# Stores from 86 partitions, issued as two transfers of 80 and 6 partitions

**Profile.** One profiled execution on the slowest core, in us unless ns is written; L12 is line 12 of the kernel. 1 busy time (PEld: TensorE's weight loads), 2 busy tenths in 40 slices (PEclk: granted clock), 3 DMA queues, 4 the chain that ended last, 5 costly groups with the idle time before them and its releaser, 6 DMA issues. The chain is left out here.

```text
span 1966.5 us, 37336 instructions
## 1 busy us (share of the span) xinstructions
PE 1409.2 (72%) x13394; PEld 1162.8 (59%) x13394; DVE 1010.2 (51%) x3367; ACT 630.8 (32%) x1586; POOL 677.4 (34%) x645
## 2 busy tenths in 40 slices
PE   0787869929788883645865259999840588888884
PEld 0785647717677762535745136777740587777772
DVE  8824443374233333522399736777157555555553
ACT  0112321103233330103676336666030333322221
POOL 4700000024476764204500112110110767667661
PEclk9999979955799995777988679999755899999996
DMA  1000010020699983422155685453012089999995
GB/s 47 2 18 6 0 41 20 16 102 0 228 296 289 304 247 84 113 84 59 47 244 245 242 260 189 142 173 99 1 50 103 34 282 295 299 281 286 281 281 146
DMA packets 144407, 291.80 MB, mean 148 GB/s; under 512 B 28088, under 2 KB 113796, under 8 KB 141716
## 3 DMA queue, kind: packets, MB, share of 16 engines
q1 hardware_dynamic: 104852, 243.75, 35.7%
q0 software_dynamic: 39424, 46.31, 11.6%
HBM read 209.85 MB, written 80.05 MB: 147 GB/s over the span
## 5 line engine op out<-in xcount | busy, mean ns | idle before, releaser
L1314 POOL DMA_INDIRECT moe_sum<-ex_y,moe_idcols x160 | 254.1, 1588 | 129.1 <-ACT ex_y L1394 81.8
L1343 PE MATMUL ex_pg<-ex_xT,ex_w 128*128 128x128 f32 x1280 | 182.2, 286 | 33.0 <-DMA ex_w<-in_m_w 17.8
L1800 PE MATMUL bi_ps<-bi_pos,bi_spread 64*32 64x128 f32 x4128 | 141.1, 292 | 89.9 <-ACT bi_spread L1810 46.5
L1306 POOL DMA_INDIRECT ex_xg<-moe_rows,moe_idcols x160 | 159.9, 999 | 104.1 <-POOLq L102 42.4
L1343 PEld LDWEIGHTS ex_pg<-ex_xT,ex_w 128*128 128x128 f32 x1280 | 158.5, 195 | 55.8 <-ACT ex_xT L1377 25.7
L1800 PEld LDWEIGHTS bi_ps<-bi_pos,bi_spread 64*32 64x32 f32 x4128 | 120.9, 116 | 110.2 <-ACT bi_spread L1810 56.8
L1394 ACT ACTIVATE ex_y<-ex_py,moe_wcols 128x256 f32<-128x256 f32 x160 | 75.8, 474 | 314.0 <-DMA moe_sum<-ex_y,moe_idcols 260.3
L1343 PE MATMUL ex_pl<-ex_xT,ex_w 128*128 128x128 f32 x1280 | 171.1, 277 | 0.0
L1352 PE MATMUL ex_py<-ex_w,ex_mid 128*128 128x256 f32 x640 | 164.8, 380 | 1.0 <-DVE ex_mid L1441 0.6
L1343 PEld LDWEIGHTS ex_pl<-ex_xT,ex_w 128*128 128x128 f32 x1280 | 158.0, 194 | 0.0
L2229 ACT ACTIVATE a_pr<-a_sc,a_nm 128x257 f32<-128x257 f32 x256 | 115.5, 500 | 100.6 <-DVE a_nm L2185 100.5
(11 more groups left out here) (364 smaller groups left out, 2766.5 us busy)
## 6 DMA issues: line engine op xcount, KB each, us to landing
ex_w<-in_m_w SPq DMA_DIRECT2D x160, 771.0 KB, 6.2
a_bt<-attn_bias SPq DMA_DIRECT2D x64, 516.0 KB, 6.0
attn_bias<-bi_T SPq DMA_DIRECT2D x14, 2322.0 KB, 8.1
moe_sum<-rt_zero SPq DMA_DIRECT2D x4, 2304.0 KB, 9.6
pj_yg<-moe_sum POOLq DMA_DIRECT2D x16, 258.0 KB
out_yg<-moe_sum SPq DMA_DIRECT2D x16, 256.0 KB, 4.0
ex_xg<-moe_rows,moe_idcols POOLq DMA_INDIRECT x160, 5.5
moe_sum<-ex_y,moe_idcols POOLq DMA_INDIRECT x160, 6.4
```

Of the source, the lines that this page charges most:

```text
L1306: nc.gpsimd.indirect_dma_start(xg[t % R][:], None, m.table, bass.IndirectOffsetOnAxis(idcols[:, t:t + 1], 0)).then_inc(x_in[t % R], 16)
L1314: nc.gpsimd.indirect_dma_start(m.sums[t % 2], bass.IndirectOffsetOnAxis(idcols[:, t:t + 1], 0), y[t % R][:], None, compute_op=ALU.add).the ...
L1343: last = nc.tensor.matmul(banks[q][:, 0, f * P:(f + 1) * P], up(r, c, f0 + f), xT[q][:, c], start=c == 0, stop=c == KC - 1)
L1800: last = nc.tensor.matmul(ps[s % 4][g * MB:(g + 1) * MB, i // 3, (i % 3) * NBK:(i % 3 + 1) * NBK], spread[s % 2][rw, c, i], pos[rw, table, ...
```

**Old kernel.**

- time, median of 3 runs (lowest, highest): 1970.43 us (1966.73, 1972.61)
- the profiled execution: its time, its span: 1968.49 us, 1966.5 us
- busy: PE, DVE, ACT, POOL: 72%, 51%, 32%, 34% of the span
- DMA over the span: 291.80 MB, mean 148 GB/s
- q1, the queue of these stores: 104852 packets, 243.75 MB, 35.7% of 16 engines' span
- projection phase: first load issued, next phase's first load issued: 747.80 us, 895.58 us
- expert input phase, first layer: first load issued, next phase's first load issued: 273.76 us, 400.03 us

**Reference program.**

```python
h = _L0_tok_ref(..., x, 256)
h = jnp.concatenate([jnp.broadcast_to(cls_tok, (h.shape[0], 1, h.shape[2])), h], axis=1)
h = h + _L0_attn_ref(_layernorm(h, axis=-1), ...)
h = h + _L0_ffn_ref(_layernorm(h, axis=-1), ...)      # 15 experts, 3 per token, and a shared one
h = h + _L1_attn_ref(_layernorm(h, axis=-1), ...)     # 16 heads, relative positions
h = h + _L1_ffn_ref(_layernorm(h, axis=-1), ...)      # 32 experts, 4 per token
```

```python
q = _split_heads(hidden_states @ Wq + bq, b, s)
k = _split_heads(hidden_states @ Wk + bk, b, s)
v = _split_heads(hidden_states @ Wv + bv, b, s)
```

**Change tried.** A function gives the two slices 0:80 and 80:86 of the partitions. Each of the three stores from 86 partitions (the rows in the expert input phase; h and v in the projection) is issued as two transfers, one for each slice, and the counts that are waited for rise accordingly. The bytes, the rows and their order are the same; the stores of q and k, and the loads into 86 partitions, stay as they were.

```diff
+def row_parts(p=TS):
+
+    cut = p // 16 * 16
+    return (slice(0, cut), slice(cut, p))
...
-                    sp.dma_start(m.rows[bass.ds(b * IT, IT)].rearrange("t p d -> p t d"), xn[q][:]).then_inc(stored[q], 16)
+                    for part in row_parts():
+                        sp.dma_start(m.rows[bass.ds(b * IT, IT), part].rearrange("t p d -> p t d"), xn[q][part]).then_inc(stored[q], 16)
...
-                    sp.dma_start(a.h[bass.ds(b, 1)].rearrange("o (u p) d -> p (o u) d", p=TS), h[:, bass.ds(b * IT, IT)]).then_inc(h_out, 16)
+                    for part in row_parts():
+                        sp.dma_start(a.h[bass.ds(b, 1)].rearrange("o (u p) d -> p (o u) d", p=TS)[part],
+                                     h[part, bass.ds(b * IT, IT)]).then_inc(h_out, 16)
...
-                    sp.dma_start(a.v[bass.ds(b, 1)].rearrange("o (u p) d -> p (o u) d", p=TS),
-                                 v[q][:].rearrange("p u h d -> p u (h d)")).then_inc(stored[q], 16)
+                    for part in row_parts():
+                        sp.dma_start(a.v[bass.ds(b, 1)].rearrange("o (u p) d -> p (o u) d", p=TS)[part],
+                                     v[q][part].rearrange("p u h d -> p u (h d)")).then_inc(stored[q], 16)
...
-                free(dve, stored[q], (b - q) * 24)
+                free(dve, stored[q], (b - q) * 32)
...
-                free(act, stored[q], (b - q) * 24)
+                free(act, stored[q], (b - q) * 32)
```

More of the change, by code:

```diff
@@ L790, in _ @@
                     sp.wait_ge(xn_ready, b + 1)
-                    sp.dma_start(m.rows[bass.ds(b * IT, IT)].rearrange("t p d -> p t d"), xn[q][:]).then_inc(stored[q], 16)
+                    for part in row_parts():
+                        sp.dma_start(m.rows[bass.ds(b * IT, IT), part].rearrange("t p d -> p t d"), xn[q][part]).then_inc(stored[q], 16)
             for q in range(2):
-                sp.wait_ge(stored[q], 16 * (B // 2))
+                sp.wait_ge(stored[q], 32 * (B // 2))
         @block.vector
@@ L811, in step @@
                     if q:
-                        dve.wait_ge(stored[0], b * 8 + 8)
+                        dve.wait_ge(stored[0], b * 16 + 16)
                     else:
-                        free(dve, stored[1], b * 8)
+                        free(dve, stored[1], b * 16)
                     norm.scale(nc, b + 1, h, xn[1 - q]).then_inc(xn_ready, 1)
@@ L1597, in _ @@
                     sp.wait_ge(v_ready, b + 1)
-                    sp.dma_start(a.v[bass.ds(b, 1)].rearrange("o (u p) d -> p (o u) d", p=TS),
-                                 v[q][:].rearrange("p u h d -> p u (h d)")).then_inc(stored[q], 16)
+                    for part in row_parts():
+                        sp.dma_start(a.v[bass.ds(b, 1)].rearrange("o (u p) d -> p (o u) d", p=TS)[part],
+                                     v[q][part].rearrange("p u h d -> p u (h d)")).then_inc(stored[q], 16)
             for q in range(2):
-                sp.wait_ge(stored[q], 48 * (B // 2))
-            sp.wait_ge(h_out, 16 * B)
+                sp.wait_ge(stored[q], 64 * (B // 2))
+            sp.wait_ge(h_out, 32 * B)
         @block.gpsimd
```

**After the run.** New time over old: 0.975, so faster.

The median fell from 1970.43 us (three runs; 1971.52 with a fourth) to 1924.27 us (four runs); against runs of the kernel before on the same chips the ratio is 0.975 (95% interval 0.9709 to 0.979). The profiled execution spans 1922.9 us instead of 1966.5. Up to the expert input phase both take 273.8 us.

| phase | before | after | difference |
|---|---|---|---|
| expert input, first layer (the rows' store) | 126.3 | 126.1 | -0.1 |
| routing and experts, first layer | 347.8 | 354.4 | +6.6 |
| projection (the stores of h and v) | 147.8 | 100.2 | -47.6 |
| bias and attention, second layer | 535.0 | 539.2 | +4.2 |
| second layer's experts and output | 535.9 | 529.2 | -6.7 |

What follows compares the result with a forecast made beforehand. The prediction took the projection's stores from 86 partitions, on few DMA engines, to set the pace, and TensorE's round after the change. Saving 36 us over seven images and 9 at the end gave 1970 - 45 = 1925 us, range 1914 to 1940.

Steps and rivals of the forecast that it cites:

- The stores set the pace in the projection: Projection: stores set the pace, 14.1 us per image; ScalarE waits 57.5 us in all for values stored two images before.
- Few engines, about 14 us per image at 21.7 GB/s: Projection stores: h and v, 532 KB, through two DMA engines with a sixteenth of q and k each, 14 us per image.
- a low mean DMA share: Projection: mean DMA share of 3 to 4 tenths, taken to mean that a store from 86 partitions lies on few engines.
- Seven images save 36 us: Projection, from image 0 to image 7: with the stores spread, each of seven images saves 5.2 us, 36 us in all.
- TensorE's round: Projection after the change: transposes, copy, q and k, and v set the pace, 9.6 or about 8.2 us, taken as 8.9.
- The end saves 9 us: End of the projection: last store and barrier take 13.3 us; with a spread store about 4 remain, saving 9.
- The rows' stores save nothing: Expert input phase: cutting the rows' stores saves nothing, since no wait is for them; ScalarE and VectorE wait for TensorE.
- The queue's rate per row is the limit; 1978 us: SyncE's queue: the split leaves the rate per row, sixteen more issues add 8 us, 1978 us; chance of slower 0.02.
- The sum, 45 us: Whole kernel: 36 us from seven projection images and 9 from the end, 1970 - 45 = 1925 us.

**Why the prediction was right, and where it was right by two errors.**

**The cause.** A store that SyncE issues from 86 partitions goes over two of the 16 DMA engines. In the projection two such stores per image, h and v, made about 13.3 us per image on those two engines, where the other work needs 8.7 or less. Cut into 80 and 6 they no longer hold it: the phase fell from 147.8 to 100.2 us, and the time by 46 us. The evidence is a pair of other cuts: 85 and 1 partitions gave 1929.2 us, 83 and 3 gave 2053.7. One engine for 83 (565 KB in 24.5 us) and two for 86 (305 KB each in 13.3 us) give the same rate of about 23 GB/s; between the bursts of q and k the core's DMA engines together moved about 23 GB/s with 83 and about 45 with 86. Small packets, read as one per engine of a store, count 2 for 86 partitions and 22 for 80 and 6.

**"The stores set the pace in the projection": right.** ScalarE waited 57.5 us for stores before and 4.2 after. The prediction only assumed that the limit was the engines and not the order in SyncE's queue; with h issued uncut from ScalarE's queue the kernel took 1960.4 us, the phase 143.2 us, so the order was not it.

**"Few engines, about 14 us per image at 21.7 GB/s": right.** The pace settles at 13.2 to 14.0 us and the rate is about 23 GB/s; the 14.1 us that the prediction compared with is a mean with a first image of 17.1 us in it. Its sign, a low mean DMA share (the page's slices there read 3, 4 and 2 tenths), doesn't tell on how many engines a store lies; that there were two was inferred from the pace.

**"Seven images save 36 us": right in size (37.6), not in its reason.** The prediction took the pace after the change to be TensorE's round (transposes, their copy, q and k, v), 8.9 us, between 9.6 from its rows and 8.2 for a higher clock. The pace was 8.71 us. But TensorE's round alone is shorter, and the loads of the experts' sums as GpSimd issues them, which the prediction named only as possibly in the way, did hold the kernel: with these loads moved to SyncE, 80 and 6 partitions each, the kernel took 1899.4 us, the images went at 7.34 us, and TensorE's granted clock was 1.00 of full speed. There TensorE's round was 7.48 us with one pause of 0.69 us. So the round had been put 1.4 us too long: the rows with 9.6 us ran at a granted clock of 0.75, and a round at full clock in the trace of before (789.57 to 797.26 us) is 7.69, not 8.2. The loads put about as much back (8.71 against 7.34 us), and that the two errors cancel is luck. How the 9.6 us of the loads divide between VectorE's waits for them and its work slowed beside GpSimd's issues was not measured. One image after the change, where GpSimd's issue of two loads runs beside VectorE's normalisation:

```profile
799.64 3.66 POOL L1470 DMA_DIRECT2D pj_yg<-moe_sum  x2 [4.67 <-DVE h L1478]
...
802.13 1.91 DVE L557 TENSOR_SCALAR pj_xn<-h,pj_ln_t 86x256 f32 x3
```

and two images later, where VectorE waits for a load:

```profile
814.99 0.96 DVE L1477 TENSOR_TENSOR h<-h,pj_yg 86x768 f32 x1 [1.67 <-DMA pj_yg<-moe_sum]
```

**"The end saves 9 us": right (9.6).** It is the landing of the last stores: with h alone cut it stayed at 13.9 us, with both cut it was 3.64.

**"The rows' stores save nothing": right.** With the rows alone cut the kernel took 1963.1 us, 0.9985 of the kernel before with an interval that holds 1.

**"The queue's rate per row is the limit; 1978 us", the way to a slower end: didn't happen.** The rows were the same in number and size, and from the values of image 0 to those of image 7 the DMA engines moved 170 GB/s instead of 99.

The sum, 45 us, met 46. Within the profiles the projection gave 47.6 us and the other phases together took 4.0 us back, which no run ties to the change. The largest steady part of that is the routing phase, 4.4 us longer, as in most profiles with the rows' stores cut; but with these alone cut the kernel was not slower.

**What to carry to other kernels.**

Where SyncE stores or loads a tile whose partition count isn't a multiple of 16, compare the pace of the phase with the bytes per image over the count's largest divisor up to 16; one cut at a multiple of 16 was enough here, and a cut at a bad place (83 of 86) cost more than none. Before moving such a load from GpSimd to SyncE, cut it likewise: against the kernel with the stores cut, moving the loads with the cut brought another 25 us here, and moving them without it cost 35. When the pace after a change is forecast from one engine's rows, take them at the clock that the engine will have, and name the next limit beside it.

**What the runs showed of the hardware that was not expected.**

Loads into 86 partitions that GpSimd issues are not held to two engines: with them the phase took 100.2 us, with the same whole loads from SyncE 137.8 us. The Trainium skill's page DMA: Bandwidth & Descriptors, section "Why a DMA increments its semaphore by 16 and not by 1", gives an exception to its rule of the largest divisor for some copies that GpSimd issues on trn2, which are spread over up to 16 engines; that these loads aren't held to two agrees with it, but no run here counts their engines.

GpSimd's loads cost in other ways. Each issue takes 1.84 us of GpSimd, VectorE had the first image's sums 14.2 us after the first issue instead of 5.1 with SyncE, and VectorE's normalisation beside an issue took 1.91 us instead of 1.05.

With the stores' waits went clock as well as time. Before, TensorE paused 3.7 to 4.5 us in each of the last five images' rounds, and its granted clock went to and fro between its two levels (1.2 and 2.4 GHz), 0.78 of full speed in the mean; with the loads on SyncE it paused about 0.7 us per image and stayed at 2.4 GHz. The same 229 instructions took 57.8 us at 0.78, 48.5 at 0.97 (after the change) and 46.1 at 1.00 (with the loads moved too).
